# Routed expert layer: second products from fp16 halves, attention added by GpSimd, rows loaded turned by DMA

## The diff under test

- The hidden product goes to `whole_hf` in fp32. ScalarE copies it to an fp16 high half, VectorE subtracts that to get the low half, and the second products are three fp16 products each, from the halves of the hidden product and of w2. The experts' w2 are therefore split in two halves as w1 and w3 are, while the attention runs.
- GpSimd adds the attention to `base`, in 16 blocks of a multiplication and an addition, in place of 64 operations of VectorE between the routed jobs.
- The rows of the main tiles are loaded turned, by DMA transposes, with the nine words of metadata of each row in a DMA of their own. TensorE's transposes and ScalarE's copies remain for the extras.
- TensorE runs a job's second products three steps behind its first products, not two.

```diff
@@
 CW, DEST = 128, 136
+META = ROWW - CW
@@
 AW_UNIT = 27
-ADDS = 3
+ADDS = 6
@@
         flat_w = wsp[:].rearrange("p s e c -> p (s e c)")
-        flat_w2 = flat_w.bitcast(F32)
@@
             "p (s t g b h) -> p s t g b h", s=2, t=TPS, g=NG, b=HI16)
-        parts = aw_row[:, 0:4 * BLK].rearrange("p (r t c) -> p r t c", r=4, t=2)
+        w2raw = aw_row[:, 2 * BLK:2 * BLK + 2 * HID].rearrange("p (r c) -> p r c", r=2)
+        parts = aw_row[:, 0:2 * BLK].rearrange("p (r t c) -> p r t c", r=2, t=2)
         unread = small[:].rearrange("p r c -> p (r c)").bitcast(F16).rearrange("p (r c) -> p r c", r=4)
+        attn_parts = aw_row[:, 0:2 * BLK].rearrange("p (r j c) -> p r j c", r=2, j=TPB)
@@
-        xr = rows[:].rearrange("p (r k) w -> p r k w", k=2)
-        xrT = units[:, 4:6, :].bitcast(F16).rearrange("p i c -> p (i c)").rearrange("p (r k s c) -> p r k s c", r=RING, k=2, s=2)
+        row_words = rows[:].rearrange("p t w -> p (t w)")
+        xr_flat = row_words[:, 0:TILES * CW].bitcast(F16)
+        xrT = xr_flat.rearrange("p (r s k c) -> p r s k c", r=MAIN_STEPS, s=2, k=2)
+        meta = row_words[:, TILES * CW:TILES * ROWW].rearrange("p (t m) -> p t m", m=META)
+        xeT = units[:, 4:6, :].bitcast(F16).rearrange("p i c -> p (i c)").rearrange("p (r k s c) -> p r k s c", r=RING, k=2, s=2)
@@
         rows32 = rows[:].bitcast(F32)
-        xr16 = xr.bitcast(F16)
-        xr32 = xr.bitcast(F32)
+        meta32 = meta.bitcast(F32)
...
         xe32 = xe.bitcast(F32)
+        whole_hf = units[:, 2:4, :]
+        half_hf = hbuf[:].bitcast(F16).rearrange("p q (s c) -> p q s c", s=2)
@@
         attn_saved = sem("attn_saved")
+        attn_part = sem("attn_part")
@@
         d_silu = sem("d_silu")
+        d_raw = sem("d_raw")
+        d_hi = sem("d_hi")
@@
         sorted_steps = sorted_rows.rearrange("(s k p) w -> s p k w", k=2, p=P)
+        sorted_halves = sorted_rows.bitcast(F16).rearrange("(s q) w -> s q w", q=2 * P)
...
         def rows_landed(eng, step):
             n = TURN_ORDER.index(step)
-            before = sum(1 if s < MAIN_STEPS else min(2, EXTRAS - 2 * (s - MAIN_STEPS)) for s in TURN_ORDER[n % AHEAD:n + 1:AHEAD])
+            before = sum(2 if s < MAIN_STEPS else min(2, EXTRAS - 2 * (s - MAIN_STEPS)) for s in TURN_ORDER[n % AHEAD:n + 1:AHEAD])
...
-        def rows16_of(job, k):
-            return xr16[:, job.step, k] if job.main else xe16[:, 2 * job.i + k]
@@
             sp.wait_ge(scratch_free, 1)
-            for e in range(NSH, NE):
-                sp.dma_start(second[:, :, e, :], wall[e, :, W2:WCOL].rearrange("p (h c) -> p h c", h=2)).then_inc(w2_ready, 16)
             def load_first(e):
                 sp.dma_start(wraw[:, e % 2, 0:W2], wall[e, :, 0:W2]).then_inc(w_in[e % 2], 16)
+                sp.dma_start(w2raw[:, e % 2], wall[e, :, W2:WCOL]).then_inc(w_in[e % 2], 16)
@@
                 if n >= AHEAD:
-                    sp.wait_ge(d_turn, n + 1 - AHEAD)
+                    sp.wait_ge(d_l1, LAST_OF_TURN[n - AHEAD] + 1)
                 if step < MAIN_STEPS:
-                    sp.dma_start(xr[:, step], sorted_steps[step]).then_inc(d_in[n % AHEAD], 16)
+                    sp.dma_start(meta[:, 2 * step:2 * step + 2], sorted_steps[step][:, :, CW:ROWW]).then_inc(d_in[n % AHEAD], 16)
+                    sp.dma_start(xrT[:, step].rearrange("p s k c -> p s (k c)"), sorted_halves[step][:, 0:2 * P],
+                                 transpose=True).then_inc(d_in[n % AHEAD], 16)
@@
-            FIRST, SECOND = 2, 4
+            FIRST, SECOND = 2, 5
@@
-            def second_weight(t, k, h):
-                e = expert(t, k)
-                return flat_w2[:, ((h * NE + NSH) * WCOL + W2) // 2:][:, bass.ds(e * (WCOL // 2), P)]
@@
                     for s in range(2):
-                        pe.lower_ap(first_weight(t, k, s, col), for_matmul_weights=True)
-            def ready_second(t, k, h):
-                if t < TILES:
-                    pe.lower_ap(second_weight(t, k, h))
+                        pe.lower_ap(first_weight(t, k, s, col), for_matmul_weights=col < W2)
@@
             def r_turn(g, r):
                 job = JOBS[UNROLL * g + r]
-                if not job.turns:
+                if job.main:
...
                 rows_landed(pe, job.step)
-                if job.turn == 0:
-                    pe.wait_ge(w_split, NE)
-                if job.turn >= 2:
-                    pe.wait_ge(d_xt, job.turn - 1)
-                for k in range(2 if job.main else job.experts):
+                if job.i >= 2:
+                    pe.wait_ge(d_xt, job.i - 1)
+                for k in range(job.experts):
                     for s in range(2):
-                        mm = pe.transpose(pT16[:, job.turn % 2, k, s, :], rows16_of(job, k)[:, s * P:(s + 1) * P], c["ident"][:])
+                        mm = pe.transpose(pT16[:, job.i % 2, k, s, :], xe16[:, 2 * job.i + k, s * P:(s + 1) * P], c["ident"][:])
                 mm.then_inc(d_turn, 1)
-                if job.turn == 0:
-                    spread_sides()
             def r_first(g, r):
...
                 job = JOBS[q]
-                pe.wait_ge(d_xt, job.turn + 1)
+                if q == 0:
+                    pe.wait_ge(w_split, NE)
+                    spread_sides()
+                if not job.main:
+                    pe.wait_ge(d_xt, job.i + 1)
+                elif job.turns:
+                    rows_landed(pe, job.step)
                 if q >= 2:
-                    pe.wait_ge(d_hf, q - 1)
+                    pe.wait_ge(d_raw, q - 1)
...
                     for k in range(job.experts):
-                        x = lambda s: xrT[:, job.turn % RING, job.t % 2 if job.main else k, s, :]
+                        x = lambda s: xrT[:, job.step, s, job.t % 2, :] if job.main else xeT[:, job.i % RING, k, s, :]
@@
                 if q == 0:
-                    pe.wait_ge(w2_ready, 16 * NE)
@@
                     for h in range(2):
-                        c0 = (2 * k + h) * P
+                        x = lambda s: half_hf[:, q % 4, s, (2 * k + h) * P:(2 * k + h + 1) * P]
+                        col = W2 + h * P
                         if job.main:
-                            w = second_weight(job.t, k, h)
+                            hi, lo = (first_weight(job.t, k, s, col) for s in range(2))
                         else:
-                            w = second[:, h, NSH + COMER[2 * job.i + k + 1], :]
-                        mm = pe.matmul(o, hbuf[:, q % 4, c0:c0 + P], w, start=(h == 0), stop=(h == 1))
+                            e = NSH + COMER[2 * job.i + k + 1]
+                            hi, lo = (wsp[:, s, e, col:col + P] for s in range(2))
+                        pe.matmul(o, x(0), hi, start=(h == 0), stop=False)
+                        pe.matmul(o, x(0), lo, start=False, stop=False)
+                        mm = pe.matmul(o, x(1), hi, start=False, stop=(h == 1))
                         if job.main:
-                            ready_second(job.t + 1, k, h)
+                            ready_first(job.t + 1, k, col)
@@
             def split_high(g, r):
-                act.wait_ge(w_in[r], 16 * (g + 1))
-                nc.scalar.activation(whi[:, bass.ds(2 * g + r, 1), 0:W2].rearrange("p o c -> p (o c)"),
-                                     wraw[:, r, 0:W2], ACT.Copy, scale=WS).then_inc(w_split_hi, 1)
+                act.wait_ge(w_in[r], 16 + 32 * g)
+                a = nc.scalar.activation(whi[:, bass.ds(2 * g + r, 1), 0:W2].rearrange("p o c -> p (o c)"),
+                                         wraw[:, r, 0:W2], ACT.Copy, scale=WS)
+                if not isinstance(g, int) or g:
+                    a = nc.scalar.activation(whi[:, bass.ds(2 * g + r, 1), W2:WCOL].rearrange("p o c -> p (o c)"),
+                                             w2raw[:, r], ACT.Copy, scale=WS)
+                a.then_inc(w_split_hi, 1)
@@
+            act.wait_ge(sides_done, 1)
+            nc.scalar.copy(sides.rearrange("p t k e -> p (t k e)"), pY[:].rearrange("p b c -> p (b c)")).then_inc(sides_ready, 1)
             def r_xt(g, r):
                 job = JOBS[UNROLL * g + r]
-                if not job.turns:
+                if job.main:
                     return
-                act.wait_ge(d_turn, job.turn + 1)
-                if job.turn == 0:
+                act.wait_ge(d_turn, job.i + 1)
+                if job.i == 0:
                     act.wait_ge(v_done, APAIRS)
-                if job.turn >= RING:
-                    act.wait_ge(d_l1, LAST_OF_TURN[job.turn - RING] + 1)
-                n = 2 if job.main else job.experts
-                nc.scalar.copy(xrT[:, job.turn % RING, 0:n], pT16[:, job.turn % 2, 0:n]).then_inc(d_xt, 1)
-                if job.turn == 0:
-                    act.wait_ge(sides_done, 1)
-                    nc.scalar.copy(sides.rearrange("p t k e -> p (t k e)"), pY[:].rearrange("p b c -> p (b c)")).then_inc(sides_ready, 1)
+                if job.i >= RING:
```

(62 more changed lines are left out.)

## What the kernel has to compute

```python
xn = layernorm(x)                                  # x is [8, 1024, 128], fp32
# attention: one number s per token, from gathered values of the batch's first row
off = (xn @ W_off + b_off)                         # 8 heads, 4 points, 2
w = softmax((xn @ W_attn + b_attn), over points)
g = take_along_axis(xn[:, 0, :], clip(int(off[..., 0])))
attn = broadcast(sum(g * w), 128) @ W_out + b_out  # = s * column sums of W_out + b_out
# ffn(x; w1, w3, w2) = silu(x @ w1.T) * (x @ w3.T) @ w2.T, 128 -> 256 -> 128
shared = ffn(xn; shared expert 0) + ffn(xn; shared expert 1)
logits = xn @ router_w.T + expert_bias             # 8 experts
rw, sel = top_k(logits, 2); rw = softmax(rw)
routed = sum over the two chosen e of rw_e * ffn(xn; expert e)
out = x + attn + shared + routed
```

## Where the time went without the edit

| what | before |
|---|---|
| time, median of 3 runs | 462.72 us (462.61 to 463.0) |
| the profiled execution's own time | 462.73 us |
| its span | 460.5 us |
| granted TensorE clock, mean | 0.955 |
| busy: TensorE, its weight loads | 389.0 us (84%), 329.7 us (72%) |
| busy: VectorE | 336.0 us (73%) |
| busy: ScalarE, GpSimd | 199.2 us (43%), 196.0 us (43%) |
| TensorE busy from 380 to 400 us | 20.00 us of 20 |
| VectorE, ScalarE, GpSimd busy there | 11.10, 7.37, 12.60 us |

### Profiler output for the unedited kernel

How to read it: one execution, slowest core, us unless ns; L and a number is a source line. 1 busy time by engine, 2 the same in 40 slices (tenths; PEclk the granted TensorE clock), 3 DMA queues, 4 the chain that set the end, 5 groups by cost and what they waited for, 6 DMA issues and landing times. The chain is left out here.

```text
span 460.5 us, 12979 instructions
## 1 busy us (share of the span) xinstructions
PE 389.0 (84%) x4485; PEld 329.7 (72%) x4485; DVE 336.0 (73%) x925; ACT 199.2 (43%) x449; POOL 196.0 (43%) x169
## 2 busy tenths in 40 slices
PE   0544776797878899999979999999999999999990
PEld 0444733455555577777757699999999999999980
DVE  5976898988914789999999788875555555555550
ACT  3797754129211335555525534443333343333420
POOL 0432402055765433333360000003888866666663
PEclk9985897789998999999999999999999999999996
DMA  8700000001161757877727254442555544423332
GB/s 304 184 2 1 1 1 1 0 30 39 39 190 37 113 95 125 159 153 146 146 41 142 64 168 121 153 142 48 65 62 74 65 55 68 54 28 30 31 26 21
DMA packets 68789, 37.13 MB, mean 81 GB/s; under 512 B 39424, under 2 KB 62336, under 8 KB 68736
## 3 DMA queue, kind: packets, MB, share of 16 engines
q1 hardware_dynamic: 57040, 27.62, 25.7%
q0 software_dynamic: 11264, 8.69, 13.9%
q10 hardware_dynamic: 432, 0.11, 0.1%
HBM read 15.13 MB, written 12.88 MB: 61 GB/s over the span
## 5 line engine op out<-in xcount | busy, mean ns | idle before, releaser
L972 POOL DMA_INDIRECT out_dram<-xT,rows x64 | 99.0, 1548 | 105.0 <-DVE xT L1404 67.7
L734 PE MATMUL pAB<-units,wsp 128*128 128x128 f16 x620 | 108.5, 219 | 0.5
L736 PE MATMUL pAB<-units,wsp 128*128 128x128 f16 x620 | 108.5, 219 | 0.0
L735 PE MATMUL pAB<-units,wsp 128*128 128x128 f16 x620 | 108.4, 219 | 0.0
L1353 DVE SCALAR_TENSOR_TENSOR hbuf<-pAB,units 128x512 f32<-128x512 f32 x78 | 53.7, 688 | 67.9 <-PE pAB L736 54.0
L957 POOL DMA_INDIRECT sorted_rows<-rows,slot x64 | 67.3, 1052 | 83.9 <-DVE hbuf L1094 62.2
L918 ACT ACTIVATE units<-pAB 128x512 f32<-128x512 f32 x78 | 46.4, 595 | 102.7 <-PE pAB L736 102.7
L761 PE MATMUL pY<-wsp,hbuf 128*128 (+1 forms) x620 | 86.9, 282 | 1.4 <-issue 0.7
L863 ACT ACTIVATE units<-pAB 128x512 f32<-128x512 f32 x64 | 37.8, 596 | 102.5 <-PE pAB L588 87.6
L761 PEld LDWEIGHTS pY<-wsp,hbuf 128*128 128x128 f32 x620 | 75.6, 192 | 2.4 <-issue 0.9
L601 PE MATMUL pY<-wsp,hbuf 128*128 128x128 f32 x512 | 71.3, 284 | 0.0
(11 more groups left out here) (150 smaller groups left out, 550.1 us busy)
## 6 DMA issues: line engine op xcount, KB each, us to landing
rows<-sorted_rows SPq DMA_DIRECT2D x32, 137.0 KB
base<-in_x SPq DMA_DIRECT2D x8, 512.0 KB, 7.4
out_dram<-base SPq DMA_DIRECT2D x16, 256.0 KB, 2.5
wraw<-in_wall SPq DMA_DIRECT2D x10, 256.0 KB
proj<-sorted_rows SPq DMA_DIRECT2D x27, 68.5 KB
wsp<-in_wall SPq DMA_DIRECT2D x10, 128.0 KB
sorted_rows<-rows,slot POOLq DMA_INDIRECT x64
out_dram<-xT,rows POOLq DMA_INDIRECT x64
```

The costliest lines, as they stand in the source:

```text
L734: pe.matmul(o, hi, x(0), start=True, stop=False)
L735: pe.matmul(o, hi, x(1), start=False, stop=False)
L736: mm = pe.matmul(o, lo, x(0), start=False, stop=True)
L972: pool.indirect_dma_start(out_rows, bass.IndirectOffsetOnAxis(ap=xr[:, job.step, t % 2, DEST:DEST + 1].bitcast(U32), axis=0), yt[:, t], No ...
```

## A guess before measuring

TensorE bounded the 78 routed jobs at 2.42 us each; a VectorE chain of 2.80 us would replace it. Over 77 intervals 77 x 0.38 = 29 us, plus 2 and about 2 back, gave 491 us, range 474 to 508.

## On the chip

Run time went up by 5.2%.

| what | after |
|---|---|
| time, median of 9 runs | 485.65 us (484.0 to 487.05), beside 461.75 us for the kernel before on the same chip |
| ratio to before | 1.0517, 95% interval 1.0497 to 1.0538: slower |
| span of the profiled execution | 483.4 us |
| granted TensorE clock, mean | 0.949 |
| busy: VectorE, ScalarE, GpSimd | 378.6, 222.4, 243.2 us |

What follows compares the result with a forecast made beforehand.

Steps and rivals of the forecast that it cites:

- this chain: In routed jobs, VectorE's product, ScalarE's copy and VectorE's low half follow each other, VectorE standing still meanwhile; 2.80 us a round.
- The round: One routed job on VectorE, from product through copy, subtraction and output additions: 2.80 us, replacing TensorE's 2.42.
- each hand-over: Between VectorE and ScalarE around the copy in a routed job: 0.07 us before it, 0.09 us after.
- the copy: ScalarE's copy of the hidden product to its fp16 high half in each routed job: 0.59 us.
- the half side product: Half a side product in VectorE's round of a routed job, counted as 0.1 us.
- GpSimd's disturbance: Extra work of GpSimd beside VectorE can only add time; no size given.
- TensorE's gain: In routed jobs, fp16 second products take 0.70 us for 0.89 and main transposes go: about 2.10 us, 0.32 less.
- the prediction's way to the other side: VectorE works during the copy, TensorE's 2.10 us sets the pace, 25 us go: about 438 us; faster given 0.07.
- the added weight splits: Splitting the eight experts' second weights on busy VectorE before the jobs may add 2 us.
- the missing first transposes: The first transposes and copies that fall away give about 2 us back.
- A TensorE clock that falls in the gaps: TensorE's clock falls when TensorE has gaps, which can only add time; no size given.

## Afterwards

### Why the prediction was right, and where its sizes were not

**Main cause, shown.** The kernel became slower, 485.65 us for 461.75, because VectorE's program has each job's low half directly behind its hidden product, so that VectorE is idle for 0.6 to 0.7 us a job until ScalarE has copied the high half. In the stretch of 64 undisturbed rounds this chain sets 2.62 us a round, where TensorE had set 2.42. With the low half moved behind the two output additions, and nothing else altered, the kernel took 463.39 us, 22.3 less. The prediction was 491 us, slower, by this chain, range 474 to 508: way and mechanism held. That 485.65 came within 6 us of 491 is in part luck, as one term was too large and another was given no size.

**The round was over-sized.** The prediction summed 2.80 us; the trace after has 2.62. From the start of the product to the start of the low half it is 1.36 us (401.99 to 403.35) and not 1.44: each hand-over took 0.03 us and not 0.07 and 0.09, for which the prediction named no row, while the copy took 0.62 for 0.59. And the half side product, 0.1 us, costs nothing: the two additions start 0.38 us apart with it and without it. Over 77 rounds, 77 x 0.20 = 15.4 us, where 29 were forecast.

**GpSimd's disturbance was named but given no size.** The prediction said only that extra work of GpSimd beside VectorE can add. While GpSimd adds the attention, the first 13 rounds take 3.13 us instead of 2.62, 6.6 us in all. With those adds shrunk to 4 of 512 columns the kernel took 479.76 us, 5.9 less, and the low half 0.69 us instead of up to 1.55. Together 15.4 + 6.6 = 22.0 us, which is what the 77 rounds lost (208.70 - 186.66). The two are not independent: with the low half moved and GpSimd's adds kept, the first 13 rounds took 2.65 us, though low halves of up to 1.40 us stand there as well. What was stretched is what reads both of its inputs from SBUF: the low half, and small multiplications of the side weights (1.25 us for one that takes 0.19 without GpSimd's adds). The hidden product, with one input in PSUM, stayed at 0.68, and the output additions, with one too, at 0.34 and 0.35. The Trainium skill says, in "SBUF — State Buffer", section "SBUF: two separate sides", that VectorE and GpSimd share one pair of ports as an exclusive lock, which a VectorE operation with two SBUF inputs contends for against a GpSimd operation that reads SBUF, for the whole instruction. The trace agrees: low halves beside GpSimd's adds took up to 1.55 us, and hidden products beside them 0.68.

**TensorE's gain was the step that failed.** The prediction gave TensorE 2.10 us a job, from 36 loads at 0.058. With the low half moved, TensorE took 2.40 a job, about what it took before, so its gain on the second products was eaten. Where it went is shown: with the low half moved and the w2 of the main jobs' second products at fixed addresses instead of addresses from registers, the round fell from 2.43 to 2.00 us in the same stretch, and loads followed each other without gaps. The prediction counted the 36 loads and nothing for the addresses between them. The fp32 products of the kernel before took register addresses for w2 too, and their loads ran without such gaps. The change has twice as many addresses there (eight a job for four) and shorter products; which of the two makes the gaps was not tried. For this reason the prediction's way to the other side, VectorE working during the copy for about 438 us, was wrong in its time: that order of work gave 463.39, a ratio of 1.0050 to the kernel before. Even in that order the halves cost 8.6 us against fp32 second products with the rest of the change kept (463.39 and 454.76).

**The rest of the change.** Turning the main rows by DMA and adding the attention on GpSimd, with fp32 second products, took 454.76 us, a ratio of 0.9878 to the kernel before: from 320 to 418 us a job takes 2.33 us there, where a job took 2.42 with the transposes. The prediction counted this gain together with that of fp16; neither could show while VectorE set the pace. The prediction gave 2 us to the added weight splits and about 2 back for the missing first transposes. Their sum fits, as the first hidden product starts at 258.94 us after and at 259.31 before, but neither size is shown: with the low half moved, and then with fixed addresses too, which alters no work ahead of the jobs, it starts at 258.68 and at 256.35. A TensorE clock that falls in the gaps was feared and did not come: the granted clock is 1.00, its 2.4 GHz level, from the first hidden product to the last.

### What to carry to other kernels

When two engines pass one job's data back and forth, lay something between the part that hands over and the part that takes back in the program of the in-order engine; moving one part behind two others was worth 22 us here. Before counting a gain in products, count also the addresses that the engine takes from registers between them. Before moving work to an engine that is idle, ask which operations of the other engines it will run beside, as GpSimd's adds cost 5.9 us here through VectorE.

### What the hardware showed unexpectedly

- With the low half moved, the register addresses of w2 in the second products went with gaps of 0.24 to 0.38 us from load to load, twice a job, and cost 0.43 us a job in all (2.43 us a round, and 2.00 with fixed addresses). The 24 loads of the first products, with weights at addresses from registers too, stood 0.055 us apart in the same kernel (403.14 to 404.40).
- A GpSimd operation of 128x512 can hold up even an operation of VectorE with 128x32 elements, 1.25 us for 0.19, and is itself stretched: its multiplications took 1.03 us ahead of the jobs, and 1.03 or 1.49 beside them.
- A hand-over between VectorE and ScalarE took about 0.03 us from the end of one record to the start of the next.
